# In-place output stage with 21 kept groups of x1 on Trainium2, and a later wait for the constants on TensorE

## The chip, the cores and the metric

The kernel runs on one core of one Trainium2 chip. The metric is the device time of one execution in microseconds (us), lower is better. The engines are TensorE (PE), VectorE (DVE), ScalarE (ACT), GpSimd (POOL), and SyncE (SP), which here issues every DMA; the DMAs of the core run on 16 DMA engines.

## What is computed

The input x holds 256 images of 64 channels and 32 by 32 pixels, in float32: 4 sequences of 64 steps.

```python
# layer 0
x = x + conv_recurrence(group_norm(x), conv_w, conv_b, h0)
# layer 1: masked batch norm over all 256 images
x = x + masked_bn(group_norm(x))
```

Layer 0 is a group norm (32 groups of 2 channels), a 3x3 convolution from 64 to 192 channels, and a gated recurrence over the 64 steps of each sequence. Its result added to x is called x1 here. Layer 1 is again a group norm of x1. Then the pixels whose sum over channels is not zero are scaled by 1/sqrt(variance + eps), where the variance of each channel is taken over all the images. So nothing of the output can be written until the last image has gone through layer 0. The masked batch norm doesn't subtract its mean from the output.

## The kernel before, in words

**Groups and tiles.** One step of the four sequences is a group: 4 images, laid out as 2 tiles of [128 partitions, 1024 pixels]. Partitions 0 to 63 hold the channels of one image and 64 to 127 those of another. There are 64 groups, and x1 of one group is 1 MiB (2 tiles of 4 KB on each of 128 partitions).

**Convolution stage.** For n = 0 to 65 each engine has a function `step` of its own. On TensorE it is `channel_sums` of group n-2 (which uses the table `staying`) and four `unit`s of group n, each of 108 matmuls (L457). ScalarE normalizes and makes the gates (L545 to L592), VectorE makes the recurrence and the statistics (L735 to L828), GpSimd the low half of the split and the addition x + h (L671, L680). SP loads group n+3, and writes x1 of group n-1 to `x1_dram` (L342), save for the last 12 groups, which stay in `X` (RESIDENT = 12).

**Start.** SP issues, in this order, the loads of group 0, weights, biases, group 1, the initial state, and last `staying` (L384). TensorE transposes the weights (L502), waits for VectorE's copies of them (`weights_laid`, L866) and then for `staying` (`consts_in`, L506), and starts step 0. VectorE has its own wait for `consts_in` ahead of its loop.

**Between the stages.** Statistics over all groups are folded, and coef_c and coef_a become ready (L886 to L925). Tiles of the convolution that are no longer needed take x1 of the first EARLY = 6 stored groups: `early_group(n)` names them (XN, XA, XH, XL, Tc, H), and `fetch_early` (L395) loads them. So KEPT = RESIDENT + EARLY = 18 groups are in the core's memory when the output stage starts.

**Output stage.** Position p = 0 to 63 runs over the groups, the 12 that stayed first (`group_at`). For each tile k of a group:
- TensorE spreads the mask over the partitions (`spread_again`, L528) into `conv`,
- ScalarE makes the factor, gain = coef_c * mask + coef_a (L640), into `results(p)`, one of four pairs of tiles (F, S, and two halves of Y),
- VectorE makes (x1 - mean) * gain (L935), from `x1_tile(p, k)` and `results(p)` into `results(p)`,
- the mean is added again in place, tile 0 by VectorE (L939), tile 1 by ScalarE (`add_mean`, L648).

SP's loop (L431 to L434) issues for each p first `fetch_x1(p + 18)`, which refills the tiles that group p was read from, once VectorE has read them (`t_done`), and then `put(p)`: two DMAs (L428) of 512 KB, one for partitions 0 to 63 and one for 64 to 127. ScalarE waits before the gain of group p until the stores of group p-4 have landed (`out_stored[p % 4]`, L639), since it writes into the same pair of tiles.

```python
if k == 0 and p >= 4:
    act.wait_ge(out_stored[p % 4], 32 * (p // 4))
```

So 46 groups (1 MiB each) are read again in this stage, and 64 are written (1 MiB each).

Of the kernel before, what the change touches and what calls it, by code (L numbers as in the profile page):

```python
# [17 lines left out]
GROUPS = STEPS  # L18
TILES = 2
NT = GROUPS * TILES  # L20
# [1 line left out]
LAST = 8  # L22
RESIDENT = XRING + LAST
LOOP_END = GROUPS - RESIDENT
EARLY = 6
KEPT = RESIDENT + EARLY
BLOCKS = 16
GN_EPS, BN_EPS = 1e-5, 1e-3
XSCALE = 512.0
WSCALE = 4096.0  # L30
# [6 lines left out]
K_S1, K_S2, K_MEAN, K_RSTD, K_FIRST, K_COUNT, K_END = 0, 2, 4, 6, 8, 10, 11  # L37
# [7 lines left out]
def constant_table():  # L45
# [6 lines left out]
    for chunk in range(4):  # L52
        for image in range(2):
# [3 lines left out]
            t[row, C_ALL + 128 * (2 * (chunk // 2) + image):][:128] = 1.0  # L57
            for place in range(BLOCKS):
                t[row, C_ROW + 8 * place + 4 * (chunk // 2) + image] = 1.0
                if chunk % 2 == 0:  # L60
                    t[8 * place + 2 * chunk + image, C_FIRST + place:C_FIRST + GROUPS:BLOCKS] = 1.0
    for image in range(2):
# [50 lines left out]
def preact_kernel(nc, x, conv_w, conv_b, h0, table, spread_dram, out, x1_dram, mask_dram):  # L113
    f32, f16, i32 = mybir.dt.float32, mybir.dt.float16, mybir.dt.int32
    ALU = mybir.AluOpType
    ACT = mybir.ActivationFunctionType
# [3 lines left out]
    out_v = out.rearrange("(b t) c h w -> b t c (h w)", b=SEQS)  # L120
# [5 lines left out]
    with ctx:  # L126
        def sb(name, shape, dt=f32):
            return ctx.enter_context(nc.sbuf_tensor(name, shape, dt))

        def sem(name):  # L130
            return ctx.enter_context(nc.semaphore(name))
# [12 lines left out]
        F = sb("F", [128, TILES, PX])  # L144
        S = sb("S", [128, TILES, PX])
        Tc = sb("Tc", [128, TILES, PX])
        H = sb("H", [128, TILES, PX])
        Y = sb("Y", [128, 2 * TILES, PX])
        MB = sb("MB", [128, TILES, PX], f16)
        MK = sb("MK", [128, 2, HALF], f16)  # L150
        MA = sb("MA", [128, GROUPS // BLOCKS, HALF], f16)
        bn1 = sb("bn1", [128, TILES, 12])
# [21 lines left out]
        first = sb("first", [128, GROUPS])  # L174
        fix = sb("fix", [128, GROUPS // BLOCKS])
        coef_a = sb("coef_a", [128, GROUPS, TILES])
        coef_c = sb("coef_c", [128, GROUPS, TILES])

        conv = ctx.enter_context(nc.psum_tensor("conv", [128, 3, PX], f32))
# [9 lines left out]
        s = {n: sem(n) for n in names}  # L189
        loaded = [sem(f"loaded{n}") for n in range(XRING)]  # L190
        mask_out = [sem(f"mask_out{p}") for p in range(2)]
        out_stored = [sem(f"out_stored{n}") for n in range(4)]
        masks_in, spread_again_in = sem("masks_in"), sem("spread_again_in")
        back_in = [sem(f"back_in{n}") for n in range(KEPT)]

# [7 lines left out]

        spread = wst[:, 0:BLOCKS, :].rearrange("p (v c) o -> p v c o", v=4)

        def results(p):

            return (F[:, :, :], S[:, :, :], Y[:, 0:TILES, :], Y[:, TILES:2 * TILES, :])[p % 4]

        def group_at(p):  # L210

            return p - RESIDENT if p >= RESIDENT else p + (GROUPS - RESIDENT)

        def flat(t):
            return t[:, :, :].rearrange("p a b -> p (a b)").bitcast(f32)

        def early_group(n):

            return (XN[:, :, :].rearrange("p k x -> p (k x)"), XA[:, :, :].rearrange("p k x -> p (k x)"),
                    flat(XH)[:, 0:TILES * PX], flat(XL)[:, 0:TILES * PX],  # L220
                    Tc[:, :, :].rearrange("p k x -> p (k x)"), H[:, :, :].rearrange("p k x -> p (k x)"))[n]

        def x1_flat(p):

            n = p % KEPT
            if n >= RESIDENT:
                return early_group(n - RESIDENT)
            return X[:, TILES * n:TILES * (n + 1), :].rearrange("p k x -> p (k x)")

        def x1_tile(p, k):  # L230

            return x1_flat(p)[:, k * PX:(k + 1) * PX]
# [18 lines left out]
        def images_of(v, g, half):  # L251


            v = v[0::3] if half == 0 else v[1:3]
            if g.i is None:
                return v[:, g.plus].rearrange("k c p -> c k p")
            return v[:, bass.ds(g.value(1), 1)].rearrange("k a c p -> (a c) k p")
# [17 lines left out]
        def kept_of(g, column=None, t=kept):  # L275

            cols = slice(None) if column is None else slice(column, column + 1)
            if g.i is None:
                return t[:, g.plus, cols]
            return t[:, bass.ds(g.value(1), 1), cols].rearrange("p a b -> p (a b)")  # L280
# [25 lines left out]
        rows_of = lambda image: slice(CH * image, CH * (image + 1))  # L306
# [4 lines left out]
        def _(sp):  # L311
# [69 lines left out]
            for seq in range(SEQS):  # L381
                half, k = ((0, 0), (1, 0), (1, 1), (0, 1))[seq]
# [18 lines left out]
            for n in range(2):  # L401
                fetch_early(n)
            sp.wait_ge(s["conv_done"], 2 * NT)
            sp.dma_start(wst[:, 0:BLOCKS, :].rearrange("p a b -> p (a b)"), spread_dram[:, :])\
                .then_inc(spread_again_in, 16)
# [1 line left out]
                fetch_early(n)  # L407
            step(At(None, GROUPS))
            sp.wait_ge(s["x1_ready"], NT)
            for n in range(4, 6):  # L410
                fetch_early(n)
            step(At(None, GROUPS + 1))

# [3 lines left out]

            sp.dma_start(MA[:, :, :], mask_dram.rearrange("(s q) r x -> (q r) s x", q=BLOCKS)).then_inc(masks_in, 16)

            def fetch_x1(p):  # L420
                sp.wait_ge(s["t_done"], TILES * (p - KEPT + 1))
                sp.dma_start(x1_flat(p), x1_dram[group_at(p)]).then_inc(back_in[p % KEPT], 16)

            def put(p):
                sp.wait_ge(s["out0_ready"], p + 1)
                sp.wait_ge(s["out1_ready"], p + 1)
                for image in range(2):
                    sp.dma_start(images_of(out_v, At(None, group_at(p)), image), results(p)[rows_of(image)])\  # L428
                        .then_inc(out_stored[p % 4], 16)

            for p in range(GROUPS):  # L431
                if p + KEPT < GROUPS:
                    fetch_x1(p + KEPT)
                put(p)  # L434
            for stored in out_stored:
                sp.wait_ge(stored, 32 * (GROUPS // 4))

        @block.tensor
        def _(pe):
# [36 lines left out]
            def step(g):  # L476

                channel_sums(g + -2)
                if g.exists():
                    wait(pe, s["xh_ready"], g.value(TILES, TILES))  # L480
                    wait(pe, s["f_done"], g.value(2, 0))
                unit(g, 0, 0)
                if g.exists():
                    wait(pe, s["hid_done"], g.value(2, -1))
                unit(g, 1, 0)
                if g.exists():
                    wait(pe, s["f_done"], g.value(2, 1))
                unit(g, 0, 1)
                if g.exists():
                    wait(pe, s["hid_done"], g.value(2, 0))  # L490
                unit(g, 1, 1)
# [11 lines left out]
                                                   ident16[:, :])  # L503
            last.then_inc(s["transposed"], 1)
            pe.wait_ge(s["weights_laid"], 1)
            pe.wait_ge(s["consts_in"], 16)  # L506
            for n in range(GROUPS + 2):
                step(At(None, n))


# [27 lines left out]
        def _(act):  # L538
# [93 lines left out]
            def gain(p):  # L632

                g = At(None, group_at(p))
                for k in range(TILES):
                    n = TILES * p + k
                    act.wait_ge(s["bc2_done"], n + 1)
                    if k == 0 and p >= 4:
                        act.wait_ge(out_stored[p % 4], 32 * (p // 4))  # L639
                    nc.scalar.activation(results(p)[:, k, :], conv[:, n % 3, :], ACT.Identity,  # L640
                                         scale=kept_of(g, k, coef_c), bias=kept_of(g, k, coef_a))\
                        .then_inc(s["gain_ready"], 1)

            def add_mean(p):

                act.wait_ge(s["t_done"], TILES * (p + 1))
                at = results(p)[:, 1, :]
                nc.scalar.activation(at, at, ACT.Identity, bias=kept_of(At(None, group_at(p)), K_MEAN + 1))\  # L648
                    .then_inc(s["out1_ready"], 1)

            gain(0)
            for p in range(1, GROUPS):
                gain(p)
# [63 lines left out]
        def _(dve):  # L717
            v = nc.vector
# [208 lines left out]
            def scale(p):  # L927

                g = At(None, group_at(p))
                for k in range(TILES):  # L930
                    dve.wait_ge(s["gain_ready"], TILES * p + k + 1)
                    if k == 0 and x1_arrived(p):
                        dve.wait_ge(back_in[p % KEPT], x1_arrived(p))
                    at = results(p)[:, k, :]
                    v.scalar_tensor_tensor(at, x1_tile(p, k), kept_of(g, K_MEAN + k), at, ALU.subtract, ALU.mult)\  # L935
                        .then_inc(s["t_done"], 1)
                dve.wait_ge(s["t_done"], TILES * p + 1)
                at = results(p)[:, 0, :]
                v.tensor_scalar(at, at, kept_of(g, K_MEAN), None, ALU.add).then_inc(s["out0_ready"], 1)  # L939

            for p in range(GROUPS):
# [22 lines left out]
```

## Time and profile before

| What | Value |
|---|---|
| median of 3 runs | 1940.58 us (1939.33 to 1941.81) |
| the profiled execution, its own time | 1941.99 us |
| its span, first to last instruction | 1940.2 us |
| PE busy | 1715.3 us (88%) |
| DVE busy | 1627.7 us (84%) |
| ACT busy | 1208.7 us (62%) |
| POOL busy | 822.3 us (42%) |
| DMA | 317.96 MB, mean 164 GB/s |

The busy times are sums over stages that have different limits. The convolution stage lasts from 27 to 1602 us of the span, the stage between to about 1637 us, and the output stage from there to the end. So the page's division into 40 slices of 48.5 us says more than the sums: the last six or seven slices are the output stage. The share of DMA is the mean share of time in which the 16 DMA engines had a packet under way; it can read a little over 1.

### The profile page before, as it was taken

How to read it: one execution, taken by the hardware profiler on the slowest of the kernel's cores; microseconds unless marked ns; L12 is line 12 of the kernel's file. 1: busy time of each engine (PE TensorE's matmuls, PEld its weight loads, DVE VectorE, ACT ScalarE, POOL GpSimd, SP SyncE). 2: the span in 40 equal slices, each digit the busy share in tenths (PEclk: the TensorE clock that was granted, in tenths of full speed). 3: DMA queues.
4: the chain of work that ended last, by engine and by line, in shares of the span. 5: the costliest groups of instructions: out<-in, count | busy, mean ns of one | idle time of the engine just before them, and what ended most of it. 6: DMA issues, size and time to landing. Idle time of an engine off the chain costs nothing.

```text
span 1940.2 us, 65708 instructions
## 1 busy us (share of the span) xinstructions
PE 1715.3 (88%) x28468; PEld 838.8 (43%) x28468; DVE 1627.7 (84%) x2759; ACT 1208.7 (62%) x1220; POOL 822.3 (42%) x535
## 2 busy tenths in 40 slices
PE   4999999999999999999999999999999993343444
PEld 2555555555555555555555555555555551000000
DVE  5788888888988988898889888989989876666667
ACT  3566666666666666666666666666666654666677
POOL 3555555555555555555555555555555541000000
PEclk9999999999999999999999999999999995555555
DMA  8354444444444444444444444445333215999999
GB/s 175 89 133 132 133 132 132 132 132 132 132 121 130 128 129 128 127 132 132 132 132 131 131 128 130 130 129 126 90 89 89 57 67 175 407 424 423 423 360 299
DMA packets 100245, 317.96 MB, mean 164 GB/s; under 512 B 11104, under 2 KB 45024, under 8 KB 86688
## 3 DMA queue, kind: packets, MB, share of 16 engines
q1 hardware_dynamic: 100000, 314.13, 53.5%
q8 instruction: 223, 3.65, 0.8%
q14 instruction: 22, 0.18, 0.0%
HBM read 191.92 MB, written 122.16 MB: 162 GB/s over the span
## 4 chain that ended last, share of the span: by engine, by line
PE 81%; DMA 11%; ACT 4%; SPq 1%; DVE 1%; issue 1%; POOL 0%; ACTq 0%; POOLq 0%; DVEq 0%
PE conv L457 78%; DMA out_dram<-Y 5%; PE sums L472 3%; DMA out_dram<-S 3%; DMA out_dram<-F 2%; ACT Y L640 1%; DMA staying<-in_table 1%; ACT S L640 1%; SPq L428 1%; DVE Y L935 0%; ACT Y L648 0%; ACT S L648 0%; ACT F L640 0%; DMA MB<-mask_dram 0%; ACT F L648 0%
## 5 line engine op out<-in xcount | busy, mean ns | idle before, releaser
L457 PE MATMUL conv<-XH,wst 64*64 64x496 f16 (+3 forms) x18432 | 1059.8, 378 | 5.9 <-DMA staying<-in_table 5.9
L457 PEld LDWEIGHTS conv<-XH,wst 64*64 64x64 f16 x18432 | 536.7, 107 | 507.6 <-issue 59.5
L680 POOL TENSOR_TENSOR X<-X,H 128x1024 f32<-128x1024 f32 x128 | 360.8, 2819 | 704.9 <-DVE H L796 704.9
L457 PE MATMUL conv<-XL,wst 64*64 64x496 f16 (+3 forms) x9216 | 545.7, 378 | 0.1
L457 PEld LDWEIGHTS conv<-XL,wst 64*64 64x64 f16 x9216 | 270.7, 107 | 232.3 <-issue 2.3
L572 ACT ACTIVATE S<-conv,both 128x1024 f32<-128x1024 f32 x128 | 154.1, 1204 | 312.1 <-PE conv L457 307.4
L562 ACT ACTIVATE F<-conv,both 128x1024 f32<-128x1024 f32 x128 | 154.1, 1204 | 282.5 <-PE conv L457 282.5
L812 DVE SCALAR_TENSOR_TENSOR Y<-MB,Y 128x1024 f32<-128x1024 f16 x128 | 286.1, 2273 | 1.7 <-DMA MB<-mask_dram 1.7
L528 PE MATMUL conv<-MA,wst 32*128 32x512 f16 x256 | 131.1, 616 | 159.3 <-ACT Y L640 74.4
L671 POOL TENSOR_TENSOR XL<-XN,XH 128x1024 f16<-128x1024 f32 x128 | 260.9, 2062 | 6.9 <-ACT XH L554 6.9
L791 DVE TENSOR_TENSOR Tc<-Tc,S 128x1024 f32<-128x1024 f32 x128 | 156.8, 1225 | 91.0 <-ACT Tc L573 91.0
L735 DVE BATCH_NORM_STATS2 bn<-X 128x6 f32<-128x512 f32 x256 | 163.1, 678 | 3.4 <-POOL X L680 3.4
L793 DVE SCALAR_TENSOR_TENSOR S<-F,Tc 128x1024 f32<-128x1024 f32 x128 | 158.3, 1237 | 4.4
L796 DVE TENSOR_TENSOR H<-F,S 128x1024 f32<-128x1024 f32 x128 | 156.8, 1225 | 4.4
L583 ACT ACTIVATE Y<-X,norm 128x1024 f32<-128x1024 f32 x128 | 151.1, 1229 | 11.3 <-POOL norm L695 11.3
L794 DVE TENSOR_TENSOR F<-F,H 128x1024 f32<-128x1024 f32 x128 | 155.5, 1215 | 0.0
L573 ACT ACTIVATE Tc<-conv,both 128x1024 f32<-128x1024 f32 x128 | 153.0, 1196 | 0.0
L592 ACT ACTIVATE Y<-Y 128x1024 f32<-128x1024 f32 x128 | 133.7, 1049 | 9.2 <-DVE Y L812 9.2
L528 PEld LDWEIGHTS conv<-MA,wst 32*128 32x128 f16 x256 | 16.6, 106 | 273.1 <-ACT Y L640 131.5
L554 ACT ACTIVATE XH<-XN 128x1024 f16<-128x1024 f32 x128 | 128.0, 1054 | 0.0
L804 DVE TENSOR_SCALAR_CACHE_REDUCE MK<-sums 128x512 f16<-128x512 f32 x64 | 44.2, 691 | 73.1 <-PE sums L472 73.1
L687 POOL TENSOR_TENSOR pw<-ve,power 128x4 f32<-128x4 f32 x67 | 70.2, 1048 | 77.6 <-DVE ve L780 77.6
(117 smaller groups left out, 1264.7 us busy)
## 6 DMA issues: line engine op xcount, KB each, us to landing
X<-in_x SPq DMA_DIRECT2D x128, 512.0 KB, 6.4
x_dram<-X SPq DMA_DIRECT2D x52, 1024.0 KB, 5.8
X<-x_dram SPq DMA_DIRECT2D x34, 1024.0 KB, 12.6
XA<-in_x SPq DMA_DIRECT2D x128, 256.0 KB, 7.3
MB<-mask_dram SPq DMA_DIRECT2D x128, 256.0 KB, 4.0
out_dram<-Y SPq DMA_DIRECT2D x64, 512.0 KB, 8.0
out_dram<-F SPq DMA_DIRECT2D x32, 512.0 KB, 7.9
out_dram<-S SPq DMA_DIRECT2D x32, 512.0 KB, 8.0
```

The costliest lines, as they stand in the source:

```text
L457: last = mm(square(to)[:, top:bottom, left:right], wst[rows_of(from_half), TAPS * wpart + tap, outs], source.rearrange("p (a b) -> p a b", ...
L562: nc.scalar.activation(pixels(F, h), halves(conv[:, bank_pair(0, h), :]), ACT.Sigmoid, bias=both[:, 0, 1:2], scale=both[:, 0, 0:1]).then_i ...
L572: nc.scalar.activation(pixels(S, h), pair, ACT.Sigmoid, bias=both[:, 1, 1:2], scale=both[:, 1, 0:1])
L573: nc.scalar.activation(pixels(Tc, h), pair, ACT.Identity, bias=both[:, 1, 2:3], scale=both[:, 1, 0:1]).then_inc(s["hid_done"], 1)
L671: nc.gpsimd.tensor_tensor(inner(XL, g, k), square(XN[:, k, :]), inner(XH, g, k), ALU.subtract)\
L680: nc.gpsimd.tensor_tensor(at, at, pixels(H, h), ALU.add).then_inc(s["x1_ready"], 1)
L735: last = v.bn_stats(bn2[:, k, 6 * h:6 * h + 6], x_tile(g, k)[:, h * HALF:(h + 1) * HALF])
L791: v.tensor_tensor(c, c, i, ALU.max).then_inc(s["g_ready"], 1)
L793: v.scalar_tensor_tensor(i, f, 1.0, c, ALU.subtract, ALU.mult)
L794: v.tensor_tensor(f, f, state, ALU.mult).then_inc(s["fh_ready"], 1)
L796: v.tensor_tensor(state, f, i, ALU.subtract).then_inc(s["h_ready"], 1)
L812: v.scalar_tensor_tensor(at, MB[:, k, :], 1.0, at, ALU.mult, ALU.mult, accum_out=keep_of(g, K_S1 + k, 1)).then_inc(s["ym_ready"], 1)
```

## The change

1. x1 of a group is overwritten by its result. `results` is gone; L935 writes into `x1_tile(p, k)`, the mean is added there, and `put` stores from there.
2. The gain of every group goes into the one pair F. ScalarE waits before each gain of group p for `t_done` of the same tile of group p-1 (VectorE has read it), and no longer for a store.
3. S and the two halves of Y hold x1 of three more groups: EARLY = 9, KEPT = 21. Group 6 is fetched with groups 4 and 5; groups 7 and 8 after the load of the masks, once the squares of groups 62 and 63 are done.
4. `fetch_x1` waits until the stores out of its tiles have landed. It is issued after `put(p)`, for the tiles of position p-3 (FETCH_LAG = 3). So 43 groups are read in the output stage.
5. At the end SP waits on 21 semaphores in place of 4.
6. TensorE waits for `consts_in` ahead of step 2 in place of ahead of step 0.

```diff
-EARLY = 6
+EARLY = 9
 KEPT = RESIDENT + EARLY
+FETCH_LAG = 3
...
-            for n in range(4, 6):
+            for n in range(4, 7):
                 fetch_early(n)
...
             sp.dma_start(MA[:, :, :], mask_dram.rearrange("(s q) r x -> (q r) s x", q=BLOCKS)).then_inc(masks_in, 16)
+            for n in range(7, 9):
+                sp.wait_ge(s["sq_done"], NT - TILES * (8 - n))
+                fetch_early(n)
             def fetch_x1(p):
-                sp.wait_ge(s["t_done"], TILES * (p - KEPT + 1))
+                sp.wait_ge(out_stored[p % KEPT], 32 * (p // KEPT))
                 sp.dma_start(x1_flat(p), x1_dram[group_at(p)]).then_inc(back_in[p % KEPT], 16)
...
             for p in range(GROUPS):
-                if p + KEPT < GROUPS:
-                    fetch_x1(p + KEPT)
                 put(p)
-            for stored in out_stored:
-                sp.wait_ge(stored, 32 * (GROUPS // 4))
+                if 0 <= p - FETCH_LAG < GROUPS - KEPT:
+                    fetch_x1(p - FETCH_LAG + KEPT)
+            for n, stored in enumerate(out_stored):
+                sp.wait_ge(stored, 32 * len(range(n, GROUPS, KEPT)))
...
             pe.wait_ge(s["weights_laid"], 1)
-            pe.wait_ge(s["consts_in"], 16)
             for n in range(GROUPS + 2):
+                if n == TILES:
+                    pe.wait_ge(s["consts_in"], 16)
                 step(At(None, n))
...
-                    if k == 0 and p >= 4:
-                        act.wait_ge(out_stored[p % 4], 32 * (p // 4))
-                    nc.scalar.activation(results(p)[:, k, :], conv[:, n % 3, :], ACT.Identity,
+                    if p >= 1:
+                        act.wait_ge(s["t_done"], TILES * (p - 1) + k + 1)
+                    nc.scalar.activation(F[:, k, :], conv[:, n % 3, :], ACT.Identity,
...
-                at = results(p)[:, 1, :]
+                at = x1_tile(p, 1)
...
-                    at = results(p)[:, k, :]
-                    v.scalar_tensor_tensor(at, x1_tile(p, k), kept_of(g, K_MEAN + k), at, ALU.subtract, ALU.mult)\
+                    at = x1_tile(p, k)
+                    v.scalar_tensor_tensor(at, at, kept_of(g, K_MEAN + k), F[:, k, :], ALU.subtract, ALU.mult)\
                         .then_inc(s["t_done"], 1)
...
-                at = results(p)[:, 0, :]
+                at = x1_tile(p, 0)
```

## Rows read from the trace of the kernel before

**Rows 1.** The page: busy share of PE and of DMA in tenths, in 40 slices.
```profile
PE   4999999999999999999999999999999993343444
DMA  8354444444444444444444444445333215999999
```

**Rows 2.** Windows: stretch; length; busy PE, PEld, DVE, ACT, POOL; then PEclk, DMA share, GB/s.
```profile
20.00:28.40 8.40, 2.50 (x38) 1.74 (x39) 6.71 (x34) 3.34 (x4) 4.65 (x3) 1.00 1.04 233
28.40:1560.00 1531.60, 1531.53 (x27376) 793.62 (x27372) 1356.35 (x2388) 959.05 (x986) 785.09 (x499) 1.00 0.46 122
1620.00:1640.00 20.00, 9.53 (x33) 4.83 (x34) 9.52 (x34) 7.30 (x12) 0.56 (x1) 0.50 0.21 54
1653.00:1872.00 219.00, 88.86 (x173) 10.84 (x172) 135.61 (x130) 143.69 (x130) 0.00 (x0) 0.50 1.02 423
1872.00:1940.00 68.00, 29.84 (x58) 3.65 (x58) 51.26 (x50) 53.72 (x49) 0.00 (x0) 0.50 0.94 291
```

**Rows 3.** Chain that ended last, in order of time: start us, length us, what.
```profile
13.00 14.04 DMA staying<-in_table
27.14 49.22 PE conv L457 x794
...
1625.49 4.68 DMA MB<-mask_dram
...
1667.96 2.30 ACT Y L640 x2
1672.01 10.84 DMA out_dram<-Y
...
1863.57 2.30 ACT Y L640 x2
```

**Rows 4.** Timeline of the start: start us, us, engine, line, instruction, [idle before].
```profile
20.47 4.07 POOL L671 TENSOR_TENSOR XL<-XN,XH 128x1024 f16<-128x1024 f32 x2 [3.44 <-ACT XH L554]
21.28 2.45 DVE L866 COPY wst<-conv 128x128 f16<-128x128 f16 x18 [2.14 <-PE conv L502]
27.14 3.98 PE L457 MATMUL conv<-XH,wst 64*64 64x512 f16 x36 [5.90 <-DMA staying<-in_table]
32.68 1.99 ACT L554 ACTIVATE XH<-XN 128x1024 f16<-128x1024 f32 x2
35.33 1.20 ACT L562 ACTIVATE F<-conv,both 128x1024 f32<-128x1024 f32 x1 [0.66 <-PE conv L457]
37.05 2.14 PE L457 MATMUL conv<-XL,wst 64*64 64x512 f16 x36
```

**Rows 5.** Timeline between the stages, around the masks of groups 62 and 63.
```profile
1611.93 0.58 SPq L395 DMA_DIRECT2D Tc<-x_dram  x1
1615.31 1.23 DVE L812 SCALAR_TENSOR_TENSOR Y<-MB,Y 128x1024 f32<-128x1024 f16 x1 [0.69 <-DMA MB<-mask_dram]
1626.20 0.55 SPq L418 DMA_DIRECT2D MA<-mask_dram  x1
1633.86 0.29 DVE L912 TENSOR_REDUCE end<-kept 128x1 f32<-128x128 f32 x1 [0.89 <-ACT Y L592]
```

**Rows 6.** Timeline of the output stage's opening and of two later groups.
```profile
1638.61 2.48 DVE L935 SCALAR_TENSOR_TENSOR F<-X,kept,F 128x1024 f32<-128x1024 f32 x2 [1.44 <-ACT F L640]
1639.56 2.30 ACT L640 ACTIVATE S<-conv,coef_a,coef_c 128x1024 f32<-128x1024 f32 x2
1642.78 2.31 ACT L640 ACTIVATE Y<-conv,coef_a,coef_c 128x1024 f32<-128x1024 f32 x2
1642.96 1.32 SPq L428 DMA_DIRECT2D out_dram<-F  x2
1645.99 2.31 ACT L640 ACTIVATE Y<-conv,coef_a,coef_c 128x1024 f32<-128x1024 f32 x2
1649.95 2.30 ACT L640 ACTIVATE F<-conv,coef_a,coef_c 128x1024 f32<-128x1024 f32 x2 [0.60 <-DMA out_dram<-F]
1881.79 2.29 ACT L640 ACTIVATE Y<-conv,coef_a,coef_c 128x1024 f32<-128x1024 f32 x2
1885.00 2.31 ACT L640 ACTIVATE Y<-conv,coef_a,coef_c 128x1024 f32<-128x1024 f32 x2
```

**Rows 7.** Windows within the last 68 us, columns as in rows 2.
```profile
1878.00:1881.00 3.00, 1.12 (x3) 0.22 (x4) 1.21 (x2) 2.44 (x3) 0.00 (x0) 0.50 0.94 227
1888.00:1908.00 20.00, 11.20 (x23) 1.38 (x22) 17.66 (x18) 18.55 (x18) 0.00 (x0) 0.50 0.99 324
1895.00:1896.00 1.00, 0.59 (x2) 0.00 (x0) 1.00 (x2) 1.00 (x2) 0.00 (x0) 0.50 1.04 385
1932.00:1936.00 4.00, 0.00 (x0) 0.00 (x0) 0.00 (x0) 0.00 (x0) 0.00 (x0) 0.50 0.97 314
1936.00:1940.00 4.00, 0.00 (x0) 0.00 (x0) 0.00 (x0) 0.00 (x0) 0.00 (x0) 0.50 0.63 209
```

More of the change, by code:

```diff
@@ L191, in preact_kernel @@
         mask_out = [sem(f"mask_out{p}") for p in range(2)]
-        out_stored = [sem(f"out_stored{n}") for n in range(4)]
+        out_stored = [sem(f"out_stored{n}") for n in range(KEPT)]
         masks_in, spread_again_in = sem("masks_in"), sem("spread_again_in")
@@ L204, in preact_kernel @@
         spread = wst[:, 0:BLOCKS, :].rearrange("p (v c) o -> p v c o", v=4)
-        def results(p):
-            return (F[:, :, :], S[:, :, :], Y[:, 0:TILES, :], Y[:, TILES:2 * TILES, :])[p % 4]
         def group_at(p):
@@ L220, in early_group @@
                     flat(XH)[:, 0:TILES * PX], flat(XL)[:, 0:TILES * PX],
-                    Tc[:, :, :].rearrange("p k x -> p (k x)"), H[:, :, :].rearrange("p k x -> p (k x)"))[n]
+                    Tc[:, :, :].rearrange("p k x -> p (k x)"), H[:, :, :].rearrange("p k x -> p (k x)"),
+                    S[:, :, :].rearrange("p k x -> p (k x)"),
+                    Y[:, 0:TILES, :].rearrange("p k x -> p (k x)"),
+                    Y[:, TILES:2 * TILES, :].rearrange("p k x -> p (k x)"))[n]
         def x1_flat(p):
@@ L427, in put @@
                 for image in range(2):
-                    sp.dma_start(images_of(out_v, At(None, group_at(p)), image), results(p)[rows_of(image)])\
-                        .then_inc(out_stored[p % 4], 16)
+                    sp.dma_start(images_of(out_v, At(None, group_at(p)), image),
+                                 x1_flat(p)[rows_of(image)].rearrange("c (k x) -> c k x", k=TILES))\
+                        .then_inc(out_stored[p % KEPT], 16)
             for p in range(GROUPS):
-                if p + KEPT < GROUPS:
-                    fetch_x1(p + KEPT)
                 put(p)
-            for stored in out_stored:
-                sp.wait_ge(stored, 32 * (GROUPS // 4))
+                if 0 <= p - FETCH_LAG < GROUPS - KEPT:
+                    fetch_x1(p - FETCH_LAG + KEPT)
+            for n, stored in enumerate(out_stored):
+                sp.wait_ge(stored, 32 * len(range(n, GROUPS, KEPT)))
         @block.tensor
```

## The prediction

> **What bounds the kernel now.** I read the page's slices first. TensorE is full through the convolution stage, and DMA in the last slices [rows 1]. The windows give the stages: from 28.4 to 1560 us PE is busy for 1531.53 of 1531.60 us, so whatever starts this stage earlier moves all that follows. From 1653 to 1872 us the DMA share is 1.02 at 423 GB/s while ACT, the busiest engine, works 143.69 of 219 us: this stretch is bound by DMA. The last 68 us are different: the rate falls to 291 GB/s, though the share is still 0.94, and ACT is busy 53.72 of 68 [rows 2]. The chain of waits names the same: the load of `staying` at the start, PE for the convolution, and then in turn "store lands, gain, store lands" [rows 3]. Gains that end such a link stand 39 groups apart at 1667.96 and 1863.57 us, so one group read and one written take 195.61 / 39 = 5.016 us (2.097 MB, 418 GB/s).
>
> **The start.** PE's first convolution matmul waits 5.90 us for `staying` and begins at 27.14. With the wait moved to step 2 the next thing it needs is `weights_laid`: VectorE's copies end at 21.28 + 2.45 = 23.73, so it begins near 23.85, which is 3.3 us earlier. The low parts (POOL, ready at 24.54) are needed only 36 matmuls later. Is the gain lost again? Its first unit would end near 32.0, but ACT makes XH of group 1 until 34.67, so the first sigmoid runs at 34.7 and not at 32.0. What waits for it is the third unit, which starts one unit (about 5.9 us) after 32.0, at 37.9, and it is done by 35.9: 2 us of cover [rows 4]. Step 2 comes long after 27.1, so the moved wait costs nothing. VectorE's own wait for the constants stays and is not ahead of any of this. I take 3.3 us. The first 36 matmuls take 3.98 us where 36 later ones take 2.14, at a granted clock of 1.00 [rows 2, 4]; a shorter idle time before them could give back up to 1.8 us of it or nothing. I take nothing.
>
> **Between the stages.** Group 6 is fetched right behind 4 and 5 and needs 2.5 us more of DMA, which ends near 1622; the store of mask 63 is issued after 1623. Group 7 is issued behind the load of MA (1626.8), group 8 when the last squares are done (1633.9). From 1620 to 1640 the DMA share is 0.21 at 54 GB/s [rows 2], so 3 MiB find room. The danger is that group 7 holds up the mask spread of group 63, a link of the chain at 4.68 us [rows 3]. The nearest rows are the spread of group 62, with two fetches of 1 MiB issued directly behind it at 1611.93: VectorE had its mask at 1615.31, 3.4 us after, no later than usual [rows 5]. So I cost it at nothing, with up to 1 us as its bound. SP has nothing else to issue while it waits for the squares: the first put is at 1642.96.
>
> **The opening of the output stage.** All gains now share F. The gain of group 1, tile 0, ran at 1639.56 in S; now it waits for VectorE's read of F, near 1639.9, and tile 1 for the next read, near 1641.1 against 1640.65. The first put moves by about 0.5 us, to 1643.5. After that the exchange F to VectorE and back takes two instructions of some 1.25 us per tile, within ACT's own period of 3.21 us a group (1642.78 to 1645.99, and 1881.79 to 1885.00) [rows 6]. So the compute side costs 3.2 us a group and waits for no store.
>
> SP issues puts 0 to 3 before the first fetch, so put 3 goes out at 1643.5 + 3 x 3.21 = 1653.1. Until then only stores are under way: one at the lone put's 227 GB/s, then two or three at 324 [rows 7], in all some 2.8 of 3.15 MB; 0.8 us is left over. The fetch for group 21 waits for the store of group 0, which landed by 1649.95 before [rows 6]: no wait.
>
> **The 43 pairs.** Groups 21 to 63 are read while puts 3 to 45 go out. SP's wait for store p-3 stands ahead of put p+1 and could starve the DMA engines. But when store p-3 lands, three puts and up to three fetches issued after it are still queued, 4 to 6 MiB against the 2 MiB of a step. So I keep 5.016 us a pair: 215.7 us. VectorE needs group p+18 only 15 steps after its fetch, so a late fetch costs nothing either.
>
> **The last 18 groups.** Here the largest term lies. Before, 18 groups were left to be computed and stored when the last read was over, in 68 us. Now compute runs ahead (3.2 us against 5.0 a group) until it meets the fetched groups, some 15 ahead, so SP can issue the stores as fast as the queue takes them. What 18.87 MB of stores need then no row shows, since before at most two or three were under way. The ends are: 324 GB/s, from a stretch that ACT fed at 1 MiB in 3.21 us (326 GB/s), so the store rate may have been ACT's; and 423 GB/s, the full queue with reads. Single microseconds of stores alone reach 385 [rows 7]. I take 385, the highest that stores alone show, since the queue is full from the start: 49.0 us. The ends give 58.2 and 44.6.
>
> **Sum, on the old span's clock.** 1653.1 + 0.8 + 215.7 + 49.0 = 1918.6; about 1.1 us from the last bytes to the end, as before, when data flowed till about 1939 [rows 7]; 0.7 us for 17 more waits of SP; together 1920.4. Less 3.3 at the start: 1917.1, against a span of 1940.2, a gain of 23.1 us. The execution profiled took 1941.99, so its like would take 1918.9; taken from the median of 1940.58 the forecast is **1917.5 us**. Of the gain 3.3 is the start, 7.4 are three reads of 1 MiB at 423 GB/s, and the rest is the tail.
>
> **Rivals.**
> - *Tail as before (24%).* Stores alone don't pass 324 GB/s however many are queued. For it: the share is 0.99 in that stretch, and after the last engine has finished, with two puts left, 314 GB/s [rows 7]. Against it: ACT's period accounts for the same rate. Compute that is after all not ahead gives the same time, 18 x 3.21 = 57.8 us. Time: 9.2 us more, 1926.7.
> - *Tail at the full rate (22%).* 423 GB/s holds on: 4.4 us less, 1913.1.
> - *Slower (5%).* Each put is two DMAs on half of the partitions each. If the 16 engines all serve the same half at a time, the rate is that of a lone put, 227 GB/s at a share of 0.94 [rows 7]; the start, where loads by halves are queued, moves 233 at a share of 1.04 [rows 2]. Without reads of 128 partitions between them the last stores could fall into that step and stay there: 18.87 MB at 227 GB/s is 83.1 us, so 1951.6. It decides at 262 GB/s, where the tail takes 72 us and the gain is used up. Against it: in 20 us of stores alone the mean was 324.
> - *Pairs slow down (6%).* If SP's waits bind, a step costs 0.2 to 0.4 us more, 9 to 17 us in all: 1926 to 1935.
> - *No effect of the order (3%).* Only the start counts, 1937.
>
> The Trainium skill, SBUF — State Buffer, section "Can I just issue two DMAs to hit both halves?", states that two concurrent DMAs on the two halves measured only 6% above one, because they serialize. By that rule the tail would run near the lone put's rate, and the slower rival would be the forecast. The trace disagrees where several puts are queued.
>
> **How the numbers follow.** The forecast has 40%. The range takes in the full rate with the bound on the start (1913.1 - 1.8, and 2 us for pairs a little faster) and the old tail with the bounds of the masks and of some of the slower pairs: 1909 to 1931 us. A measurement of this kernel can tell 0.2%, or 3.9 us, from no change. Slower by over that needs a tail under some 250 GB/s or pairs at 5.6 us: 5%. Within it: 3%. Faster: 92%.
>
> **What would show it.** PE's first L457 near 23.9 us. No idle time of ACT L640 that a store ends; instead waits of VectorE L935 for `x_dram` fetches from about group 40 on. Windows at share 1.02 and 423 GB/s until about 1866 us, then stores alone at 385 GB/s, with ACT and VectorE idle for the last 40 us or so. The forecast is wrong if the pairs' windows fall below 415 GB/s, if the store-only windows stay at 324 or fall to 220, or if ACT still works until the end.

## The result, and the profile after

The changed kernel takes 1919.95 us (median of 4 runs, 1919.0 to 1920.62) against 1940.93 us for the kernel before on the same chip, a ratio of 0.9892 with a 95% interval of 0.9875 to 0.991. That is 21.0 us less. The forecast was 1917.5 us with a range of 1909 to 1931. The profiled execution took 1919.0 us with a span of 1917.2; the sum had given 1917.1 for the span. That the two agree so closely is partly luck: several terms were off by 2 to 4 us and cancel, as shown below.

The start comes first. These are rows of the chain of waits of the changed kernel; those of before are [rows 3]. VectorE's copies of the weights are now what TensorE waits for, and it starts at 23.38 us in place of 27.14.

```profile
20.86 2.47 DVE wst L872 x18
23.33 0.04 issue
23.38 16.78 PE conv L462 x207
```

The page's slices of busy time. Before, DVE and ACT were busy to the last slice; now they stop some 40 us before the end, while DMA stays full.

```profile
DVE  5788888898888888899988888889888886999660
ACT  3566666666666666666666666666666653999760
PEclk9999999999999999999999999999999997555555
DMA  8354554454444544444445554544433316899999
```

Windows of the output stage, with the columns of [rows 2]: the opening, the pairs of store and read, the stores alone, and the last 5 us.

```profile
1639.70:1660.00 20.30, 12.36 (x25) 1.51 (x24) 19.96 (x20) 20.30 (x20) 0.00 (x0) 0.50 0.90 264
1660.00:1868.00 208.00, 112.20 (x218) 13.74 (x218) 171.39 (x165) 180.41 (x166) 0.00 (x0) 0.50 1.02 422
1872.00:1912.00 40.00, 0.00 (x0) 0.00 (x0) 2.68 (x3) 1.15 (x1) 0.00 (x0) 0.50 1.02 417
1912.00:1917.20 5.20, 0.00 (x0) 0.00 (x0) 0.00 (x0) 0.00 (x0) 0.00 (x0) 0.50 0.35 142
```

The third row is the one to set beside [rows 7]. Before, stores alone moved 324 GB/s at a DMA share of 0.99 in their better stretches. Now they move 417 GB/s at a share of 1.02. The share tells nothing of this: it says that a packet was under way, not how fast it went.

Rows of the timeline of the changed kernel, at the opening of the output stage; [rows 6] are those of before.

```profile
1634.84 2.48 DVE L941 SCALAR_TENSOR_TENSOR X<-X,kept,F 128x1024 f32<-128x1024 f32 x2 [1.44 <-ACT F L646]
1636.22 2.40 ACT L646 ACTIVATE F<-conv,coef_a,coef_c 128x1024 f32<-128x1024 f32 x2 [0.32 <-DVE X L941]
...
1639.73 12.56 SPq L432 DMA_DIRECT2D out_dram<-X  x8
...
1652.34 1.58 SPq L426 DMA_DIRECT2D X<-x_dram  x1
```

The two instructions at the top are the exchange through F: the gain of group 1 waits 0.32 us for VectorE. The row of 12.56 us merges puts 0 to 3 with SP's waits for their results. Put 0 took SP 1.32 us, put 3 began at 1649.42 and took 2.88 us, and the first read goes out only then.

The waits of the output stage: engine, line, what for, total us, times, longest. No wait of ScalarE for a store is left; VectorE waits for reads, as the forecast said.

```profile
DVE X L941 <- DMA X<-x_dram: 19.1, 11, 1.8
...
ACT F L646 <- DVE X L941: 14.2, 11, 1.5
...
DVE Y L941 <- DMA Y<-x_dram: 3.6, 2, 1.8
```

### The profile page after: what moved, and what is told of

Read it like the earlier page. It is cut to its first block, busy times and chain, and to the rows that moved or that the text cites. A ratio compares the mean times of both kernels' runs of the same rounds, so it can differ in the third digit from the quotient of the medians.

```text
span 1917.2 us, 65783 instructions
## 1 busy us (share of the span) xinstructions
PE 1715.4 (89%) x28468; PEld 835.8 (44%) x28468; DVE 1627.6 (85%) x2759; ACT 1207.5 (63%) x1220; POOL 822.6 (43%) x535
## 4 chain that ended last, share of the span: by engine, by line
PE 82%; DMA 10%; ACT 2%; DVE 2%; issue 1%; SPq 0%; POOL 0%; DVEq 0%; ACTq 0%; POOLq 0%
PE conv L462 79%; DMA out_dram<-X 4%; PE sums L477 3%; DMA X<-x_dram 2%; ACT F L646 1%; DMA out_dram<-XH 1%; DMA out_dram<-S 1%; DMA out_dram<-XA 1%; DMA XA<-x_dram 1%; DMA XA<-in_x 0%; DVE X L941 0%; SPq L432 0%; ACT X L654 0%; DMA MB<-mask_dram 0%; DVE XA L941 0%
## 5 line engine op out<-in xcount | busy, mean ns | idle before, releaser
L646 ACT ACTIVATE F<-conv,coef_a,coef_c 128x1024 f32<-128x1024 f32 x128 | 157.4, 1334 | 31.5 <-DVE X L941 14.2
L941 DVE SCALAR_TENSOR_TENSOR X<-X,kept,F 128x1024 f32<-128x1024 f32 x74 | 91.8, 1281 | 22.4 <-DMA X<-x_dram 19.1
## 6 DMA issues: line engine op xcount, KB each, us to landing
X<-x_dram SPq DMA_DIRECT2D x25, 1024.0 KB, 17.3
Y<-x_dram SPq DMA_DIRECT2D x6, 1024.0 KB, 17.3
```

The lines of the kernel that those rows point to most:

```text
L646: nc.scalar.activation(F[:, k, :], conv[:, n % 3, :], ACT.Identity, scale=kept_of(g, k, coef_c), bias=kept_of(g, k, coef_a))\
```

## The experiments

Ratios are to the kernel before on the same chip. The question after the forecast held: is each term what I said it was, and why do stores alone now run at 417 GB/s when nothing about the stores themselves has changed? Theory A: each put is two DMAs of 64 partitions, and all DMA engines work through them in the same order. How fast that goes depends on how far the engines are apart in the queue. The reads of 128 partitions bring them apart; an empty queue brings them together again. Theory B: depth of the queue is all, and the old tail was slow since only two or three puts were under way. No row shows a single DMA engine, so theory A can be judged by rates alone; what the issue and landing times say of both stands at the end of this section.

**The unchanged kernel again**, as a control beside later runs.

> The changed kernel unaltered, on the same chip as the two beside it. 1919 to 1920 us, ratio 0.989; the opening loses some 9 us against the full rate and the last 18 groups run at 417 GB/s.

Measured: 1919.44 us, ratio 0.9895 (0.988 to 0.991).

**The later wait for the constants alone**, on the kernel before:

```diff
-            pe.wait_ge(s["consts_in"], 16)
             for n in range(GROUPS + 2):
+                if n == TILES:
+                    pe.wait_ge(s["consts_in"], 16)
```

> The kernel before with the later wait for the constants alone. My sum: the first L457 matmul 3.3 us earlier and the end as much, ratio 0.9983, some 1937.3 us. Rival (the start is absorbed by a later wait): PE starts earlier and the span stays within 1 us of before.

Measured: 1937.5 us, ratio 0.9987 (0.9977 to 0.9997), so 2.5 us less with 0.6 to 4.5 as the interval. Its first convolution matmul starts at 23.37 us. The gain is clear of zero; whether it is 3.3 or 3.8 us, or no more than the 1 us of the rival, the times alone can't tell. The span of its profiled execution is 7.9 us shorter than that of before, far more than the start can give, so executions of nearly the same kernel differ by some us elsewhere.

**18 kept groups in place of 21**, on the changed kernel:

```diff
-EARLY = 9
+EARLY = 6
...
-            for n in range(4, 7):
+            for n in range(4, 6):
...
-            for n in range(7, 9):
+            for n in range(7, 7):
```

> The changed kernel with EARLY = 6 (18 kept groups, 46 groups read in the output stage), in place, lag 3. If the three reads cost their bytes at the full rate: 3 x 2.48 = 7.4 us more than the changed kernel, about 1927. Rival (the early reads only displaced other traffic, or the opening gains from earlier reads): less than 3 us more.

Measured: 1926.76 us, ratio 0.9934 (0.9913 to 0.9954). That is 0.0039 to 0.0042 above the changed kernel's two ratios, some 8 us, against 7.4 expected; each ratio has an interval of about 0.002 to either side. Three reads cost about their bytes, and its stores alone run at 418 GB/s too, so the number of kept groups is not what sets the rate:

```profile
1880.00:1912.00 32.00, 0.01 (x1) 0.00 (x0) 6.29 (x6) 5.74 (x6) 0.00 (x0) 0.50 1.02 418
```

**ScalarE waits for the store of p-4 again**, on the changed kernel:

```diff
+                    if k == 0 and p >= 4:
+                        act.wait_ge(out_stored[(p - 4) % KEPT], 32 * ((p - 4) // KEPT + 1))
                     if p >= 1:
                         act.wait_ge(s["t_done"], TILES * (p - 1) + k + 1)
```

> The changed kernel, but ScalarE waits before the gain of group p for the stores of group p-4 again, as before the change; in place and 21 kept groups stay. If the gain in the tail comes from compute running ahead of the stores, the last 18 groups take 65 us again in place of 45, ScalarE works to the end, and the time is 1936 to 1941. Rival (the tail's rate comes from storing out of the x1 tiles, or from the order of reads and stores): stays within 5 us of the changed kernel, 1920 to 1925.

Measured: 1933.43 us, ratio 0.9969 (0.9959 to 0.9979), some 14 us more than the changed kernel. The cause is as expected, the size is not: the time lies below the 1936 to 1941 us expected, as I had the tail back at 65 us, and it took some 60. Its window:

```profile
1872.00:1932.00 60.00, 27.25 (x54) 3.28 (x52) 46.62 (x45) 48.64 (x45) 0.00 (x0) 0.50 0.95 296
```

ScalarE is busy to the end and the stores run at 296 GB/s, close to the 291 of [rows 2]. Storing out of the x1 tiles and the new order of reads and stores stayed in, so neither is what made the tail fast. The one line that mattered for the tail is the wait of ScalarE for a store. Against the kernel before this one is only some 6 us faster, though the start (3.3 to 3.8) and three reads (7.4) are worth about 11; the new opening gives some of it back (it is priced in the next section).

**A drained queue ahead of put 46**, behind the last read. On the changed kernel:

```diff
             for p in range(GROUPS):
+                if p == 46:
+                    last = p - 1 - FETCH_LAG + KEPT
+                    sp.wait_ge(back_in[last % KEPT], x1_arrived(last))
+                    for q in range(p - 3, p):
+                        sp.wait_ge(out_stored[q % KEPT], 32 * (q // KEPT + 1))
                 put(p)
```

> The changed kernel, but SP waits ahead of put 46 until every read and every store up to 45 has landed; then 18 groups of stores go out with nothing to hold them back. Theory A (the rate of stores by halves depends on how far the DMA engines are apart, and only the reads of 128 partitions bring them apart; an emptied queue brings them together): 220 to 330 GB/s in the tail, 12 to 38 us more than the changed kernel, 1932 to 1958. Theory B (a deep queue alone gives the full rate): 415 GB/s in the tail, only the drain of some 2 to 3 us more, 1923.

Measured: 1934.68 us, ratio 0.9975 (0.9964 to 0.9986), 15 us more than the changed kernel. The last results are ready at 1877.2 us, SP issues puts back to back from 1873.44 on, and still:

```profile
1880.00:1932.00 52.00, 0.00 (x0) 0.00 (x0) 0.00 (x0) 0.00 (x0) 0.00 (x0) 0.50 1.00 335
```

All compute engines are idle, the DMA share is 1.00, and 335 GB/s is what 18 groups of stores get when they start from an empty queue, though SP waits for no result behind the first put. So it is not enough that compute is ahead. Theory B is not refuted by that: its 415 GB/s was expected of a deep queue, and this queue was never deep (a store landed 5.6 us after its issue, see below).

**The same drain ahead of put 40**, with `p == 40` in the diff above.

> The changed kernel with the same drain ahead of put 40, so that six pairs of store and read follow it and then the 18 groups of stores. Both theories: the drain costs 2 to 3 us and some slower microseconds behind it, 3 to 7 us in all, 1923 to 1927; under theory A the reads restore the full rate and the tail again runs at 415 GB/s. If the tail runs at 330 or less here too, theory A's part about the reads is wrong.

Measured: 1926.74 us, ratio 0.9936 (0.9913 to 0.9958), 7 us more than the changed kernel. The windows are those of the first microseconds behind the drain, of the pairs that follow, and of stores alone.

```profile
1844.00:1852.00 8.00, 2.06 (x4) 0.25 (x4) 1.77 (x2) 3.44 (x3) 0.00 (x0) 0.50 0.95 229
1852.00:1872.00 20.00, 6.17 (x12) 0.75 (x12) 11.51 (x11) 11.00 (x10) 0.00 (x0) 0.50 1.01 412
1876.00:1920.00 44.00, 0.00 (x0) 0.00 (x0) 5.17 (x6) 4.58 (x4) 0.00 (x0) 0.50 1.02 417
```

Eight microseconds at 229 GB/s, then 412, and the stores alone keep 417 to the end. So six pairs with reads, at a lag of 3, bring the rate back, and it stays for the 18 groups of stores when the reads stop.

**18 groups stored from an empty queue, before any read:**

```diff
-FETCH_LAG = 3
+FETCH_LAG = 18
...
+            sp.wait_ge(s["out1_ready"], 18)
             for p in range(GROUPS):
                 put(p)
```

> The changed kernel, but SP issues no put until 18 groups are computed, and fetches start behind put 18 (lag 18): 18 MiB of stores alone, from an empty queue, with no wait for compute. Theory A: 220 to 330 GB/s for these 18 groups, 57 to 86 us. Theory B (depth of the queue alone): 415 GB/s, 45 us. The total is some 50 us longer than the changed kernel and is not the question.

Measured: 2019.32 us, a single run. A window in its stores, of 18 MiB:

```profile
1700.00:1756.00 56.00, 2.85 (x6) 0.25 (x4) 1.80 (x2) 3.98 (x4) 0.00 (x0) 0.50 1.00 336
```

The same 336 GB/s as in the drained tail, at a wholly different place. Both lie just above the 330 that I had put as the upper end for theory A. This run shows one thing more. Behind these stores each put has a read of 128 partitions beside it, for over 200 us, and yet:

```profile
1850.00:1900.00 50.00, 18.44 (x36) 2.27 (x36) 28.30 (x27) 30.89 (x27) 0.00 (x0) 0.50 0.99 366
```

VectorE waits there for reads issued only three positions ahead, and SP waits for ScalarE's results, so little is in flight. Reads of 128 partitions by themselves don't bring 422 GB/s.

**A smaller lag.** FETCH_LAG = 1 and 2 in place of 3.

> The changed kernel with FETCH_LAG = 1: the first read goes out behind put 1 and not behind put 3, once store 0 has landed. If the opening, in which stores alone ran at 257 to 276 GB/s for some 20 us, loses 8 us against the full rate because it lacks reads, earlier reads give back 2 to 5 us: 1915 to 1918. Rival (with lag 1 SP holds only one put and one read behind the store it waits for, and the queue runs dry): the pairs take over 5.1 us each and the time is 1925 or more.

> The changed kernel with FETCH_LAG = 2. First theory: 1 to 3 us less than the changed kernel, 1917 to 1919. Rival (queue runs dry): not at this lag, no difference within 1 us.

Measured with lag 2: 1918.64 us, ratio 0.9896 (0.9881 to 0.9911), no difference from the changed kernel that these runs can tell; its stores alone run at 414 GB/s from 1872 to 1912 us. Measured with lag 1: 1949.9 us, ratio 1.0058 (1.0044 to 1.0072), slower than the kernel before. The rival named the right side, but half of its mechanism is wrong:

```profile
1656.00:1904.00 248.00, 114.52 (x223) 14.01 (x222) 180.50 (x173) 189.72 (x173) 0.00 (x0) 0.50 1.01 377
1912.00:1944.00 32.00, 0.00 (x0) 0.00 (x0) 0.00 (x0) 0.00 (x0) 0.00 (x0) 0.50 1.00 337
```

SP holds little behind the store that it waits for, but the queue doesn't run dry, the share is 1.01. The pairs run at 377 GB/s, a step of about 5.6 us. The last of the stores alone behind them run at 337 and not at 417. They don't start there. The last read is issued at 1882.19 us and has landed before 1896, and behind it the rate sinks step by step:

```profile
1888.00:1896.00 8.00, 0.00 (x0) 0.00 (x0) 3.14 (x3) 2.69 (x3) 0.00 (x0) 0.50 1.01 408
1896.00:1904.00 8.00, 0.00 (x0) 0.00 (x0) 0.00 (x0) 0.00 (x0) 0.00 (x0) 0.50 1.02 377
1904.00:1912.00 8.00, 0.00 (x0) 0.00 (x0) 0.00 (x0) 0.00 (x0) 0.00 (x0) 0.50 1.00 362
```

From 1896 us on only stores are under way, so a stretch of stores doesn't simply inherit the rate of the pairs before it and keep it.

**Early reads moved into the opening.** One (late8) or two (late78) of the three added early reads go out behind puts 0 and 1. The edit of late8:

```diff
-            for n in range(7, 9):
+            for n in range(7, 8):
...
             for p in range(GROUPS):
                 put(p)
+                if p == 0:
+                    fetch_early(8)
```

> The changed kernel with the read of kept group 8 (position 20) behind put 0 in place of ahead of the output stage: 1 MiB more of traffic in the stage (2.5 us at the full rate), but a read of 128 partitions among the first stores. Theory A: the opening's rate rises from 257 GB/s to some 300, which pays for about the read itself: within 2 us of the changed kernel. Rival (the opening is only bound by compute at 1 MiB in 3.2 us): the added read fits in or costs nothing, and the rate between puts 0 and 3 rises by just its bytes.

> The same with kept groups 7 and 8 behind puts 0 and 1. Theory A: with reads from the second microsecond on, the engines come apart sooner, 400 GB/s is reached before 1656 us in place of 1660; 5 us of reads are added and 4 to 6 us of slow opening are removed: within 2 us of the changed kernel. If it is more than 2 us faster it is the better version.

Measured: 1921.33 us, ratio 0.9906 (0.9891 to 0.9921), and 1922.89 us, ratio 0.9917 (0.9903 to 0.993); 1.9 and 3.5 us more than the control of 1919.44. From 1652 to 1656 us the rate is 406 and 423 GB/s where the control has 325, so reads among the first stores do raise the rate of the opening, as theory A expected of them, though more bytes in flight would do the same. They cost 2.5 and 5.0 us of added bytes and give back only 0.6 and 1.5 us of them. With two of them the loss is beyond the 2 us expected. No version tried is faster than the changed kernel by more than the runs can tell.

**Issue and landing times, read together.** The runs above were made with theory A in mind. Their traces hold a plainer account that they didn't aim at. First the time that SP is busy issuing a put (two DMAs) when it issues them back to back, in the tail of the changed kernel and then in that of the drained one:

```profile
1882.77 2.79 SPq L432 DMA_DIRECT2D out_dram<-XA  x2
1885.66 2.77 SPq L432 DMA_DIRECT2D out_dram<-XH  x2
...
1901.38 3.18 SPq L432 DMA_DIRECT2D out_dram<-XA  x2
1904.66 2.89 SPq L432 DMA_DIRECT2D out_dram<-XH  x2
```

And the median time from issue to landing of these stores, again of the changed kernel (a put early and a put late in the tail) and then of the drained one:

```profile
out_dram<-XN SPq DMA_DIRECT2D x2, 512.0 KB, 11.9
out_dram<-S SPq DMA_DIRECT2D x2, 512.0 KB, 9.8
...
out_dram<-XN SPq DMA_DIRECT2D x2, 512.0 KB, 5.5
out_dram<-S SPq DMA_DIRECT2D x2, 512.0 KB, 5.6
```

With nothing but stores to issue SP sends a put every 2.9 us in the changed kernel and every 3.1 us in the drained one, that is 364 and 339 GB/s. At 417 GB/s the DMA engines need only 2.51 us for a put. So in the changed kernel they move stores faster than SP sends them, and live on what is still queued from the pairs: the landing time shrinks by some 0.37 us with each put, 2.2 us over the six puts from XN to S, and the rows have 11.9 and 9.8. In the drained kernel little is queued, the landing time stays at 5.6 us, and the rate equals SP's pace. With lag 1 both are seen in one tail: the landing time falls from 8.3 to 5.5 us while the rate falls from 408 to 337.

The bytes in flight can be estimated as rate times landing time:

| Stretch | GB/s | Landing, us | In flight, MB (estimate) |
|---|---|---|---|
| pairs, lag 3 | 423 | 17.3 | 7.3 |
| pairs, lag 2 | 423 | 12.5 | 5.3 |
| stores alone, changed kernel | 417 | 11.9 to 9.8 | 5.0 to 4.1 |
| pairs, lag 1 | 371 | 8.9 | 3.3 |
| pairs behind 18 held groups | 363 | 7.4 (stores), 10.8 (reads) | about 3.3 |
| stores alone from an empty queue | 335, 336 | 5.6 | 1.9 |
| stores alone before the change | 324 | 5.3 | 1.7 |

The last column contains the rate and so can't prove a cause by itself. But for the pairs the edits to the lag set how much is in flight, and below some 4 MB the rate falls with it, at a DMA share near 1 throughout; the stores alone lie on the same line. That is theory B with one addition, that SP didn't keep the queue deep with these stores alone. It also says why six pairs bring the rate back in the kernel drained ahead of put 40: reads cost SP as little as 0.33 us for 1 MiB, so SP sends six puts and six reads, 12.6 MB, in 22.4 us, more than 422 GB/s can clear. Theory A isn't needed for any of these rows, and its claim that 128-partition reads suffice is against two of them. What is not shown is why SP needs 2.9 us for a put here when it sometimes needs 1.25, why less in flight means a lower rate at the same share, and whether SP's pace sets the 335 GB/s or follows from it. A run with the same stores and fewer or cheaper issues would tell; none was made.

## Why the prediction was right, point by point

- **The start.** Forecast 3.3 us, first matmul near 23.85; measured 3.76 us, at 23.38. The weights' chain was 0.4 us early in this trace; in the other traces with this edit the first matmul stands between 23.29 and 23.90. The first 36 matmuls again took 3.97 us (3.46 to 3.98 in the others), so the bound of 1.8 us more was rightly not taken.
- **Between the stages.** The first gain starts at 1633.61 us in place of 1637.37: again 3.76. From the start of the matmuls of `sums` at 1602.15 (1598.58 after) to that gain it took 35.2 us before and 35.0 after, so the three early reads cost nothing that these traces show; other executions differ here by about 1 us. The wait for the mask spread of group 63 in the chain was 4.15 us, against 4.68 before.
- **The exchange through F.** 0.5 us forecast. Put 0 goes out at 1639.73 against 1642.96, 3.23 earlier, so 0.53.
- **The opening, too cheap.** The step "put 3 goes out at 1653.1 ... 0.8 us is left over" and then the full rate at once is where the sum failed most. On the clock after, it gives 3.15 MB by 1650.6 us and 418 GB/s from there, 7.1 MB by 1660. The window has 20.30 us at 264 GB/s, 5.36 MB. The missing 1.7 MB are 4.1 us. The first read left SP only at 1652.34, since put 3 took SP 2.88 us to issue; the stores before it ran at 257 GB/s and not at 324, and the rate came up two to three pairs later. The trace of before had such a climb behind its own first puts, and I didn't price it.
- **The pairs.** 5.016 us forecast, taken from steps of which two took 5.6 and 5.7 us. The steady part now runs at 4.955 us (15 steps from 1792.21 to 1866.54): 2.6 us less over 43. SP's wait for store p-3 cost nothing at lag 3. At lag 1 it would have cost more than the whole change brings, so the rival of slow pairs was real, and was priced too low for that case.
- **The tail.** 385 GB/s taken, 417 measured: 45.3 us for 18.87 MB in place of 49.0, 3.7 less. The mechanism in the forecast, compute ahead so that the stores need not wait, is shown by the coupled kernel. The reason given for the rate holds in its second half only. "The queue is full from the start" is so, by what the pairs had left in it: stores issued between 1866 and 1876 us landed 12 to 15 us later. "SP can issue the stores as fast as the queue takes them" is not: SP sent a put every 2.9 us where the DMA engines took one in 2.51, and the backlog lasted for 18 groups. From an empty queue the same stores gave 335 GB/s. The rival of the full rate was the right one for this term. The slower rival was right that the tail can fall to a lower rate without the reads, but its price was too high, 227 GB/s where 335 was measured, and its reason, all engines at the same half, is not shown.
- **The end.** 1.1 us and 0.7 for SP's waits forecast. From 1912.0 on the rate falls, to 142 GB/s over 5.2 us; at the full rate these 0.74 MB take 1.8 us. So the end costs 3.4 us, 1.6 more than the two terms. Why the last bytes come so slowly was not tried.
- **The balance** on the span: -0.5 by put 0, +4.1, -2.6, -3.7, +1.6 make -1.1 us by these round figures, against +0.1 between forecast and trace. The 2.5 us between the forecast time and the median are no term of the sum: the execution profiled before lay 1.4 us above its median of 1940.58, the one after 0.95 us below its median. For an execution like the profiled one the forecast was 1918.9, and it took 1919.0.

Behind the rates: the Trainium skill, SBUF — State Buffer, section "Door 1: The DMA port swizzle (why [64,N] ≈ [32,N])", states that 64 partitions of one half reach half of the memory's DMA ports. A lone put's 227 GB/s agrees with that if its two halves go out one after the other. The same page's section "Can I just issue two DMAs to hit both halves?" says that they serialize. These runs don't agree: DMAs by halves moved 335 GB/s from an empty queue and 417 behind reads. Which halves are served at the same time in those stretches no row shows.

## What to carry to other kernels

A stage whose DMA share is 1.0 is not at its limit by that: compare GB/s between stretches of equal share. Where an engine waits for a store before it may compute, the last groups pay for compute and store in turn; writing in place lets compute run ahead and leaves the tail to DMA alone. The rate of a stretch depends on what stood before it in the queue, so keep enough in flight, and don't let the queue empty between a mixed stretch and a stretch of stores. Beside the rate look at the time to landing: if it shrinks from DMA to DMA, the issuing engine is slower than the DMA engines, and the rate will last only as long as the backlog.

## What the runs showed of the hardware that was not expected

- Stores of 64 partitions each, with nothing else under way: 227 GB/s for a lone put, 335 and 336 GB/s for 18 groups from an empty queue at two different places, 337 at the end of the tail at lag 1, and 414 to 418 GB/s behind pairs at lag 2 or 3, at a DMA share of 0.94 to 1.03.
- SP, when it only issued stores of 512 KB, sent two of them in 2.9 to 3.1 us. A backlog hid that for 18 groups at 417 GB/s; without one the rate was 335.
- Pairs of a store and a 128-partition read moved 423 GB/s with an estimated 5 to 7 MB in flight, and 363 to 377 with about 3.3 MB, at shares of 0.99 to 1.02.
- Two or three pairs with reads after an empty queue brought the rate from 229 to over 410 GB/s.
- One group of lag can decide: the lag of 1, 2 or 3 groups gave ratios of 1.0058, 0.9896 and 0.9895.
